# Spreading the decays of an SSM layer over the partitions by broadcast loads instead of TensorE transposes

**Profiler page.** How to read it: one execution, slowest core, us unless ns; L and a number is a source line. 1 busy time by engine, 2 the same in 40 slices (tenths; PEclk the granted TensorE clock), 3 DMA queues, 4 the chain that set the end, 5 groups by cost and what they waited for, 6 DMA issues and landing times.

```text
span 990.8 us, 22369 instructions
## 1 busy us (share of the span) xinstructions
PE 897.5 (91%) x6324; PEld 786.5 (79%) x6325; DVE 727.5 (73%) x2099; ACT 500.2 (50%) x1259; POOL 590.4 (60%) x649
## 2 busy tenths in 40 slices
PE   3898999999999999999986489999999999479998
PEld 2677878778788787787765289999999999468887
DVE  4466788888998889888888345555665555599993
ACT  3332555555545555545432235555555555466563
POOL 5434454777877777777746775555555545356561
PEclk8776999999999999999997679999999999789999
DMA  7300000000111000000037522332222222223332
GB/s 190 88 12 1 12 11 12 28 27 17 28 32 32 22 23 27 27 23 17 17 92 223 168 59 82 83 85 66 67 64 59 59 65 65 71 79 107 102 96 53
DMA packets 72056, 59.12 MB, mean 60 GB/s; under 512 B 19168, under 2 KB 61467, under 8 KB 71984
## 3 DMA queue, kind: packets, MB, share of 16 engines
q1 hardware_dynamic: 63440, 41.88, 16.2%
q0 software_dynamic: 8544, 16.34, 5.0%
HBM read 35.62 MB, written 23.81 MB: 60 GB/s over the span
## 4 chain that ended last, share of the span: by engine, by line
PE 49%; DVE 24%; issue 14%; POOL 9%; ACT 1%; DMA 1%; SPq 0%; DVEq 0%; POOLq 0%; ACTq 0%
PE psum L972 13%; PE psum L957 13%; DVE arena L1509 4%; DVE arena L1861 4%; PE psum L650 4%; POOL x_slots L1367 3%; PE psum L652 3%; PE psum L651 3%; PE psum L805 2%; PE psum L788 2%; DVE arena L1866 2%; DVE h_all L1557 2%; PE psum L966 2%; DVE arena L1517 2%; POOL arena L1343 2%
## 5 line engine op out<-in xcount | busy, mean ns | idle before, releaser
L1194 ACT ACTIVATE arena<-psum,arena 128x128 f32<-128x128 f32 x556 | 158.5, 368 | 129.2 <-PE psum L957 129.2
L1400 POOL DMA_INDIRECT y_tokens<-arena x139 | 140.4, 1010 | 128.9 <-DVE arena L1811 100.6
L957 PE MATMUL psum<-arena 128*128 128x128 f32 x1112 | 151.0, 280 | 5.7 <-DVE arena L1804 3.3
L972 PE MATMUL psum<-arena 128*128 x1112 | 154.3, 281 | 0.5 <-DVE arena L1811 0.4
L1367 POOL DMA_INDIRECT x_slots<-arena,idx x128 | 127.9, 999 | 34.5 <-issue 33.6
L957 PEld LDWEIGHTS psum<-arena 128*128 128x128 f32 x1112 | 138.5, 196 | 6.9 <-issue 3.8
L972 PEld LDWEIGHTS psum<-arena 128*128 128x128 f32 x1112 | 136.5, 193 | 6.0 <-issue 0.9
L1798 DVE COPY arena<-arena 128x644 f32 x139 | 77.4, 557 | 74.0 <-issue 56.6
L1804 DVE TENSOR_SCALAR arena<-psum,lng,lnb 128x128 f32<-128x128 f32 x139 | 56.9, 409 | 41.9 <-PE psum L966 41.4
L1509 DVE TENSOR_TENSOR_SCAN arena<-psum,arena 124x496 f32<-124x496 f32 x64 | 72.5, 1174 | 6.5 <-PE psum L788 6.2
L1337 POOL TENSOR_TENSOR arena<-arena 128x496 f32<-128x496 f32 x32 | 39.9, 1248 | 33.5 <-DVE arena L1537 33.4
(11 more groups left out here) (283 smaller groups left out, 2235.8 us busy)
## 6 DMA issues: line engine op xcount, KB each, us to landing
arena<-x_slots SPq DMA_DIRECT2D x139, 64.5 KB
arena<-y_tokens SPq DMA_DIRECT2D x16, 448.0 KB
arena<-in_x SPq DMA_DIRECT2D x16, 256.0 KB, 3.0
out_tokens<-arena SPq DMA_DIRECT2D x16, 224.0 KB
y_tokens<-arena POOLq DMA_INDIRECT x139
x_slots<-zero_src SPq DMA_DIRECT2D x33, 64.5 KB, 3.9
moe_all<-in_x SPq DMA_DIRECT2D x4, 512.0 KB, 5.5
x_slots<-arena,idx POOLq DMA_INDIRECT x128, 2.4
```

The lines of the kernel that those rows point to most:

```text
L957: last = nc.tensor.matmul(psum[:, 2 + b.q % 2, k * 128:(k + 1) * 128], w1_blk[b.q % 4][:, k * 128:(k + 1) * 128], hT[b.q % 2], start=True, ...
L972: last = nc.tensor.matmul(psum[:, 4 + c.q % 2, 0:F], EHT[c.q % 2][:, k * 128:(k + 1) * 128], w2[:, ds(at + k * F, F)], start=(k == 0), sto ...
L1194: last = nc.scalar.activation(EHT[t.q % 2][:, k * 128:(k + 1) * 128], psum[:, 2 + t.q % 2, k * 128:(k + 1) * 128], ACT.Silu, bias=w1_blk[t ...
L1400: nc.gpsimd.indirect_dma_start(out=y_tokens, out_offset=bass.IndirectOffsetOnAxis(ap=xb[t.q][:, F:F + 1].bitcast(i32), axis=0), in_=YO[t.q ...
```

**Starting point.**

| | before |
|---|---|
| median of 3 runs | 988.29 us (986.98 to 990.58) |
| profiled execution, its time | 992.59 us |
| profiled execution, its span | 990.8 us |
| busy: TensorE matmul / VectorE / ScalarE / GpSimd | 91% / 73% / 50% / 60% |
| GpSimd's second gate multiplication (L1337) of two neighbouring steps starts at | 361.35 us and 391.24 us |
| first block of the expert stage (L957) in the chain of waits | 570.27 us |

**Task.**

```python
dt = softplus(dt + dt_bias)
decay = exp(dt * A)                       # A = -exp(A_log), one per head
dtx = dt[..., None] * xh
def step(h, inp):
    dec_t, dtx_t, B_t, C_t = inp
    h = dec_t[:, :, None, None] * h + dtx_t[..., None] * B_t[:, None, None, :]
    return h, einsum('bhpn,bn->bhp', h, C_t)
...
y = ys + D_skip * xh
y = y * silu(z)
y = y * rsqrt(mean(y * y) + EPS) * norm_w
```

**Patch.** The decays of a unit are transposed once (16 rows: two sequences, two chunks, four heads), copied by ScalarE to SBUF, and a running product of each row is formed on VectorE (`cum_decays`). The SyncE queue stores decays and running products to DRAM and loads them back with the same 12 rows on all 124 partitions, one load per sequence, each in two pieces of 112 and 12 partitions. The two diagonal quarters of the table are scanned in SBUF in place in one instruction for each sequence; the third quarter is the last column of the first chunk's scan times the running product of the second chunk. The scan of a unit's first sequence, the first part of dt and the exponential are moved into the end of the step before, some parts of each engine's order change places, and one of GpSimd's scatters moves between the two powers. Squares and the gate are computed in other buffers. Cut to its core:

```diff
+    dec_rows_of = nc.dram_tensor("dec_rows_of", (2, 2, 12, CH), fp32, kind="Internal").ap()
...
-        L0 = take(CH, NH, L)
-        L1 = take(CH, NH, CH)
-        M0 = take(CH, NH, L)
-        M1 = take(CH, NH, CH)
-        Tg = take(128, 2, UT)
+        DB = [take(CH, 12, CH) for _ in range(2)]
+        M = take(CH, 3, NH, CH)
         Yg = take(128, 2, UT)
-        Sq = take(128, 2, UT)
+        diag8 = take(CH, 8, CH)
...
-                for u in range(2, UNITS):
-                    load(u)
+
+                def decays_out(b):
+                    sp.wait_ge(S.cum_ready, b + 1)
+                    for n in range(2):
+                        later(sp, db_here[n], 32 * (b - 1))
+                    for n in range(2):
+                        sp.dma_start(dec_rows_of[b % 2, n, 0:8, :], dec_st[b % 2][8 * n:8 * n + 8, 0, :])\
+                            .then_inc(S.dec_stored, 16)
+                        sp.dma_start(dec_rows_of[b % 2, n, 8:12, :], dec_st[b % 2][8 * n + 4:8 * n + 8, 1, :])\
+                            .then_inc(S.dec_stored, 16)
+
+                def decays_in(b):
+                    sp.wait_ge(S.dec_stored, 64 * (b + 1))
+                    for n in range(2):
+                        later(sp, S.m_ready, 2 * (b - 1) + n + 1)
+                        for p0, p1 in ((0, 112), (112, CH)):
+                            sp.dma_start(DB[n][p0:p1, :, :].rearrange("p r t -> p (r t)"),
+                                         rows(dec_rows_of[b % 2, n].rearrange("r t -> (r t)"), p1 - p0)
+                                         .rearrange("p o t -> p (o t)"))\
+                                .then_inc(db_here[n], 16)
+
+                for t in range(UNITS + 1):
+                    if t + 2 < UNITS: load(t + 2)
+                    if t >= 1: decays_out(t - 1); decays_in(t - 1)
...
-                sp.wait_ge(S.yg_ready, 2 * UNITS - 2)
+                sp.wait_ge(S.pr_ready, UNITS - 1)
...
-                def decays(c, n):
-                    w = 2 * c + n
-                    if n == 0:
-                        pe.wait_ge(S.xd_ready, c + 1)
-                        pe.wait_ge(S.dec_ready, c + 1)
-                    else:
-                        pe.wait_ge(S.scan_done, w)
-
-                    for h in range(NH):
-                        for k in range(2):
-                            col = (h % 2) * L + k * CH
-                            last = nc.tensor.transpose(psum[0:CH, 5 + h // 2, col:col + CH],
-                                                       dec[c % 2][:, 2 * n + k, h:h + 1].to_broadcast([CH, CH]),
-                                                       ident[0:CH, 0:CH])
-                    last.then_inc(S.pb_ready, 1)
+                def dec_rows(b, a):
+                    pe.wait_ge(S.dec_ready, b + 1)
+                    if a is not None:
+                        pe.wait_ge(S.tanh_done, a + 1)
+                    nc.tensor.transpose(psum[0:16, 1, 0:CH], dec[b % 2].rearrange("p j h -> p (j h)"),
+                                        ident[0:CH, 0:CH]).then_inc(S.dect_psum, 1)
 
                 def mix(c, n):
                     w = 2 * c + n
                     pe.wait_ge(S.m_ready, w + 1)
+                    pe.wait_ge(S.xd_ready, c + 1)
...
-                        nc.tensor.matmul(o, Xd[:, 2 * n, h * HD:(h + 1) * HD], M0[:, h, :],
+                        nc.tensor.matmul(o, Xd[:, 2 * n, h * HD:(h + 1) * HD], M[:, 0:2, h, :],
                                          start=True, stop=False)
                         last = nc.tensor.matmul(o[:, CH:L], Xd[:, 2 * n + 1, h * HD:(h + 1) * HD],
-                                                M1[:, h, :], start=False, stop=True)
+                                                M[:, 2, h, :], start=False, stop=True)
...
-                    if c is not None: decays(c, 0); scores(c, 0)
                     if 0 < t <= XPARTS - 1:
                         pe.wait_ge(wsq_ready, t + 1)
                     if b is not None: dt_projection(b, t); bc_projection(b)
+                    if c is not None: scores(c, 0)
                     if a is not None: x_transposes(a)
                     if b is not None: projection(b, 0, d)
                     if a is not None: conv(a, b)
-                    if d is not None: hh_transposes(d, a, t)
                     if c is not None: mix(c, 0)
                     if a is not None: conv_rows(a)
-                    if c is not None: scores(c, 1); decays(c, 1)
+                    if c is not None: scores(c, 1)
+                    if d is not None: hh_transposes(d, a, t)
+                    if b is not None: projection(b, 1, None)
                     if m is not None: ranks(m, d)
                     if t == COUNT_AT:
                         pe.wait_ge(S.hhT_ready, d + 1)
                         pe.wait_ge(S.lg_ready, d)
                         counts(FULL_GROUPS)
                     if d is not None: logits(d)
-                    if b is not None: projection(b, 1, None); projection(b, 2, None); x_rows(b)
+                    if b is not None: dec_rows(b, a); projection(b, 2, None); x_rows(b)
                     if t == COUNT_AT + 1:
                         pe.wait_ge(S.moe_ready, d)
                         entries(1)
...
                     if c is not None: mix(c, 1)
                     if b is not None: projection(b, 3, d)
                     if d is not None: shared_down(d, a, b)
-                    if c is not None: output(c)
                     for n in parts_at(t): windows(n)
                     if a is not None: hn_transposes(a, d, t)
+                    if c is not None: output(c)
                     if c is not None: row_sums(c)
...
+                def dec_copy(b):
+                    act.wait_ge(S.dect_psum, b + 1)
+                    later(act, S.dec_stored, 64 * (b - 1))
+                    nc.scalar.activation(dec_st[b % 2][:, 1, :], psum[0:16, 1, 0:CH], ACT.Copy)
+                    nc.scalar.activation(dec_st[b % 2][:, 0, 1:], psum[0:16, 1, 1:CH], ACT.Copy)\
+                        .then_inc(S.dect_copied, 1)
...
+                    if b is not None: silu(b, 0)
+                    if a is not None: convT_copy(a)
                     if d is not None: normed(d)
-                    if b is not None: silu(b, 0)
-                    if d is not None: stage(d)
-                    if a is not None: convT_copy(a)
+                    if a is not None: tanh(a)
+                    for n in parts_at(t): squares(n)
+                    if d is not None: hhT_copy(d); stage(d)
                     if b is not None: bc_silu(b)
-                    if d is not None: hhT_copy(d)
-                    if a is not None: tanh(a); relu(a)
-                    for n in parts_at(t): squares(n)
+                    if a is not None: relu(a)
+                    if b is not None: dec_copy(b)
                     if b is not None: silu(b, 1)
                     if c is not None: square(c, 0)
                     if b is not None: silu(b, 2)
                     if d is not None: shared_silu(d)
                     if a is not None: norm(a)
                     if c is not None: square(c, 1)
+                    if a is not None: hnT_copy(a)
                     if b is not None: silu(b, 3)
-                    if a is not None: hnT_copy(a)
                     if d is not None: residual_input(d)
...
-                    link(pool, S.pool_link, nc.gpsimd.tensor_tensor(ee2, euler[0:CH, :], dA, ALU.pow))
-
-                    nc.gpsimd.tensor_tensor(dec[b % 2].rearrange("p j h -> p (j h)"), ee2, keep[:, :],
-                                            ALU.mult).then_inc(S.dec_ready, 1)
+                    nc.gpsimd.tensor_tensor(dec[b % 2].rearrange("p j h -> p (j h)"), euler[0:CH, :], dA, ALU.pow)\
+                        .then_inc(S.dec_ready, 1)
...
-                    if b is not None: exp_of(b)
-                    if v is not None and v < UNITS - 5: scatter(v, (2, 3))
+                    if v is not None and v < UNITS - 5: scatter(v, (2,))
+                    if b is not None: decay_of(b)
                     if a is not None: add_bias(a)
                     if c is not None: gate(c, 0)
-                    if b is not None: decay_of(b)
+                    if v is not None and v < UNITS - 5: scatter(v, (3,))
                     if a is not None: rstd_of(a)
                     if c is not None: gate(c, 1)
                     if c == UNITS - 1: scatter(UNITS - 4, (0, 1))
...
                     if c is not None: rr_of(c)
                     if c == UNITS - 1: scatter(UNITS - 4, (2,))
                     if early: scatter(u, (1,))
+                    if a is not None: exp_of(a)
...
-                def long_scans(c, n):
-                    dve.wait_ge(S.pb_ready, 2 * c + n + 1)
-
-                    for g in range(2):
-                        V.tensor_tensor_scan(
```

(108 more changed lines are left out.)

22 lines of the change are left out of this document (8 added, 14 removed).

**Forecast.** TensorE was taken to bound the steady steps: 2.0 us less work, a quarter of the gain given back to VectorE's wait, leaves 1.4 to 1.5 us per step, 20 us over fourteen full steps; 968 us, between 956 and 984.

**Effect.** New time over old: 1.0211, so slower.

| | before | after |
|---|---|---|
| median | 984.51 us (10 runs) | 1005.89 us (10 runs) |
| ratio after / before, 95% interval | | 1.0211 (1.0183 to 1.0238) |
| profiled execution: its time / its span | 992.59 / 990.8 us | 1007.3 / 1005.5 us |
| two steps before the scatters begin: a step takes | 30.2 us | 28.0 us |
| ten steps with scatters: a step takes | 30.2 us | 33.3 us |

The change made the kernel 2.1% slower. (Lengths of steps are distances between starts of one GpSimd instruction that runs once a step, the power behind the mean squares, L1343 before and L1359 after.) The loss has a sharp beginning. Up to the fourth of these starts the changed kernel gained 16.3 us, in part by a higher granted clock between 72 and 104 us (1.00, before 0.73); in the ten steps after it, those in which GpSimd also issues eight scatters a step, it lost 30.5 us. The expert stage took the same time.

A forecast was written before the change was run, and what follows sets the result against it.

The forecast's parts named there:

- TensorE is the limit, and loses 2.0 us per step: Steady steps: TensorE, busy 31.36 of 32 us, sets the 29.9 us step; 16 transposes go, one comes, 2.0 us less.
- VectorE's terms: VectorE's work per step: two new scans 4.5 us together, products 4.4 us, running product 0.3 us; about 1.6 us more.
- Neither engine becomes the limit by work alone: Steady steps: VectorE gains about 1.6 us and TensorE loses 2.0 us, yet neither limits the step by its work.
- VectorE waits 1 to 2 us per step for the loads: Before VectorE's first scan: some 1 to 2 us waiting on the DRAM path, giving back a quarter of the gain.
- store and load near 10 us: DRAM path from running product to first scan: near 10 us, with about 2.5 us for the store.
- 8.5 us of other work: VectorE between running product and first scan: about 8.5 us of other work and waits to cover the DRAM path.
- The last steps gain nothing: Last steps, where GpSimd's scatters set the pace: no gain from the change.
- The strongest way to the other side: Broadcast loads land several us late, VectorE stands before its scan, each step grows 1 us: about 1003 us.

**Why the prediction was wrong.**

The main cause: the new scans read both of their inputs from SBUF, and a GpSimd operation that begins while such a scan runs stands still nearly until it ends, 3.0 us per step. Once GpSimd also had eight scatters to issue in a step, this made a ring of waits through GpSimd, ScalarE and TensorE the limit: 33.3 us a step instead of 28. With the scans cut in halves and their second input read from PSUM, the kernel took 955.05 us instead of 1005.89, and 984.51 before the change; with halves alone, both inputs in SBUF, 993.46 us.

The second part of the loss is ScalarE's order and the low clock behind TensorE's wait: with only silu(b, 1) moved ahead and the scans as they were, the kernel took 985.43 us, the time of before. Either edit takes the loss away; only the one on the scans also brings the gain, and both together give no more (955.30 us).

- "TensorE is the limit, and loses 2.0 us per step" held as long as nothing else took over. The steps before the scatters went from 30.2 to 28.0 us, and with the holding off and one ScalarE wait taken away a step with scatters took 28.0 us.
- VectorE's terms were near: scans 4.4 us per step (forecast 4.5), products 2.36 + 2.2 = 4.6 us (4.4), running product 0.41 us (0.3).
- "Neither engine becomes the limit by work alone", and with it a step set by TensorE, is the step that failed, because I weighed only TensorE and VectorE there, by busy time. GpSimd was busy 23.82 of 32 us before, which looks like slack; after, from the norm's power to the bias it worked 18.8 us on end without waiting for another engine. For the change put the decay power ahead of the bias, the relu behind the bias, the copies of the decays behind the relu and the next silu behind the copies, so that nearly all of GpSimd's work of a step came to lie on a path back to itself. And I priced each instruction by columns alone: a scan of 992 columns at 2.2 us, not what it costs the engine beside it.
- "VectorE waits 1 to 2 us per step for the loads" did not happen: 4.2 us in the whole kernel. I had put store and load near 10 us, 2.5 of them for the store; measured were 7.2 us, 2.2 until the loads are issued and 4.9 for a sequence's loads, less than the 8.5 us of other work that I had counted between. Loading a fifth of the rows left the time at 1005.67 us.
- "The last steps gain nothing" held: from the last start of the norm's power in the ten steps to the expert stage it was 82.7 us before and 84.3 us after.
- The strongest way to the other side, late loads, had a fitting time, about 1003 us, and the wrong mechanism; that the time fits is chance.
- Not foreseen at all was what the gap does to TensorE's clock. Behind a stretch of 4 us in which TensorE was busy for 1.16 us, with a wait of 2.1 us in it, it ran 6 us at a granted 0.50 (1.2 GHz). With silu(b, 1) moved ahead in ScalarE's order the wait only moved to the shared expert's first product, 1.7 instead of 2.1 us, yet the clock stayed at 1.00 and the kernel took 985.43 us, 20 us less.

The Trainium skill, page "SBUF — State Buffer", section "Who interferes with whom", says that a VectorE instruction with two SBUF inputs contends with a GpSimd instruction that reads SBUF, since its second input comes through a read interface that the two share. The traces agree: GpSimd's power behind the mean squares took 2.88 us beside such a scan and 1.04 us beside one whose second input was in PSUM.

**What to carry to other kernels.**

When an operand moves from PSUM to SBUF, look at what GpSimd does at that moment: a long VectorE instruction with both inputs in SBUF can cost GpSimd nearly its own length, here 1.84 us for a scan of 2.2 us, and moving it in the order here only chose who paid (1013.37 us). Put one operand in PSUM where there is room for it, or at least cut the instruction; the run that did the first had other values where the ones should stand, so a kernel that computes the layer this way was not measured. Before counting a gain on a busy engine, follow the new order of every engine once round the step, silu by silu and copy by copy, since an engine that is busy three quarters of the time can be the limit as soon as its whole order lies on a path back to itself. The steps in which that engine has less to do, here those without scatters, show what the gain would be.

**What the runs showed of the hardware.**

- GpSimd's scatter (an indirect DMA with its row numbers in SBUF) is held off as well: 0.97 us alone, 2.86 us beside the scan. The scans themselves never got longer, 2.211 to 2.225 us in all 32.
- The holding off ends with the VectorE instruction: GpSimd's product, 0.2 us long, ended in the same hundredth of a microsecond as the scan, and with the scan in halves the power took 1.85 us instead of 2.88. The scan's columns cost the same in halves, 1.17 us for 496, as in one, 2.22 us for 992, but for some 0.1 us.
- It is not only scans. Beside a plain product on VectorE with both inputs in SBUF a small GpSimd operation took 0.30 us, and beside a longer reduction with one input 0.19 us, its usual length (changed kernel; VectorE and the GpSimd operation beside it):

```profile
358.61 0.49 DVE L1648 TENSOR_TENSOR arena<-arena 124x128 f32<-124x128 f32 x2
358.65 0.30 POOL L1336 TENSOR_SCALAR neg<-arena 124x4 f32<-124x4 f32 x1
```

```profile
48.08 1.19 DVE L1658 TENSOR_REDUCE h_all<-moe_all 128x16 f32<-128x1024 f32 x1
48.26 0.19 POOL L1336 TENSOR_SCALAR neg<-arena 124x4 f32<-124x4 f32 x1 [2.74 <-DVE arena L1472]
```

- It goes one way in these traces. A scan of 124x128 elements with both inputs in SBUF that began at 378.03 us, during a GpSimd power (377.12 to 378.75 us), took 0.42 us, as did all 16 of its kind.
